# Second routed expert layer: slots inverted by one-hot products and rows gathered per chunk, in place of rows scattered into slots

### Which function is being tuned?

```python
xn = (xf - mu) / jnp.sqrt(var + 1e-05) * ln_gamma + ln_beta
logits = jnp.clip(xn @ Wr.T, -CLAMP, CLAMP)
...
probs = ex / (ex.sum(-1, keepdims=True) + 1e-12)
top_p, top_i = jax.lax.top_k(probs, K)
...
rank = jnp.arange(Sslots, dtype=counts.dtype) - offsets[e_s]
cap = max(1, math.ceil(math.ceil(T * K * CF) / E))
kept = rank < cap
pos = jnp.where(kept, rank, cap)
buf = jnp.zeros((E, cap, D), x.dtype).at[e_s, pos].set(xn[t_s], mode='drop')
gu = jnp.einsum('ecd,efd->ecf', buf, W12)
g, u = (gu[..., :D_FF], gu[..., D_FF:])
h = jax.nn.silu(g) * u
y = jnp.einsum('ecf,edf->ecd', h, W3)
y_slot = y[e_s, jnp.minimum(pos, cap - 1)] * (w_s * kept.astype(x.dtype))[:, None]
out = jnp.zeros((T, D), x.dtype).at[t_s].add(y_slot)
```

### What was edited?

The second routed layer gets a function of its own, `gathered_experts`. Routing goes in two halves of eight tiles. The normalised rows are stored in HBM in token order. For each pair of token and choice, one-hot rows mark the low seven bits of its slot and its block of 128 slots; 32 products of those marks, summed in one PSUM bank, give for each of the 5120 slots the token's number within its tile and the tile's. From that VectorE makes two lists: the pair number of each slot, to which results are scattered, and the token, from which rows are gathered. GpSimd gathers the rows of each chunk with one indirect DMA per 128 slots (40 in all), four chunks ahead, between the scatters of the results (40, as before). The position gathers that ran among the chunks are issued before the rows' (18 at the stage's start, where eight were). The slot buffer of this layer and its clearing are gone. A constant array of the one-hot work is loaded at the stage's start. The weight splits are spread differently: three of them come within the first chunks.

```diff
--- before.py
+++ after.py
...
@@ -1149,6 +1169,497 @@
                     if ch:
                         down(ch - 1)
                 down(chunks - 1)
+
+
+def gathered_experts(nc, tag, g, route, weights, weights_loaded, gates, tokens, prefetch):
+    E, NF, NB, BT, K, cap = 8, 4, 2, 8, 2, L1_CAP
+    with stage(nc, hold=g["held"]) as (stack, sems):
+        sb, ps, sem = alloc(nc, stack, sems)
...
+            @block.gpsimd
+            def _(pool):
+                def gather(ch):
+                    if ch >= 4:
+                        pool.wait_ge(s["rT_ps_ready"], ch - 3)
+                    for a in pieces(ch):
+                        b = block_of(ch, a)
+                        nc.gpsimd.indirect_dma_start(
+                            out=rows[:, ch % 4, a, :], out_offset=None, in_=route.slots_in,
+                            in_offset=bass.IndirectOffsetOnAxis(ap=source[:, b:b + 1], axis=0)
+                            ).then_inc(rows_in[ch % 4], 16)
+
+                def scatter(ch):
+                    pool.wait_ge(s["y_ready"], ch + 1)
+                    for a in pieces(ch):
+                        b = block_of(ch, a)
+                        nc.gpsimd.indirect_dma_start(
+                            out=tokens, out_offset=bass.IndirectOffsetOnAxis(ap=where[:, b:b + 1], axis=0),
+                            in_=y[:, ch % 2, a, :], in_offset=None, bounds_check=K * NT * P - 1, oob_is_err=False
+                            ).then_inc(y_out[ch % 2], 16)
+
+                pool.wait_ge(*route.slots_cleared)
+                prefetch(pool, None)
+                for q in range(4):
+                    pool.wait_ge(copied[q], 16)
+                pool.wait_ge(s["where_ready"], 2)
+                for ch in range(4):
+                    gather(ch)
+                for ch in range(chunks):
+                    if ch + 4 < chunks:
+                        gather(ch + 4)
+                    scatter(ch)
+
...
+                def choose(b):
+                    r = slice(BT * b, BT * b + BT)
+                    dve.wait_ge(s["exp_out"], b + 1)
+                    first_of_max(prob[:, r], b, 0)
+                    step.then(nc.vector.scalar_tensor_tensor(out=lg[:, r], in0=sel[:, 0, r], scalar=-2.0,
+                                                             in1=prob[:, r], op0=ALU.mult, op1=ALU.add))
+                    first_of_max(lg[:, r], b, 1)
+                    nc.vector.tensor_tensor(pick[:, r], sel[:, 0, r], sel[:, 1, r], ALU.add).then_inc(s["sel_ready"], 1)
+
+                def set_slots(b):
+                    r = slice(BT * b, BT * b + BT)
+                    dve.wait_ge(s["ranks_ready"], b + 1)
+                    tt(part[:, :, r], sel[:, :, r], ranks[b].unsqueeze(1).broadcast_to([P, K, BT, E]), ALU.mult)
+                    red(rank[:, :, r], part[:, :, r], ALU.add)
+                    step.then(nc.vector.tensor_scalar(late[:, :, r], rank[:, :, r], float(cap), 1.0e6, ALU.is_gt, ALU.mult))
+                    step.then(nc.vector.scalar_tensor_tensor(out=base[:, :, r], in0=down[:, :, r], scalar=-float(cap),
+                                                             in1=rank[:, :, r], op0=ALU.mult, op1=ALU.add))
+                    step.then(nc.vector.scalar_tensor_tensor(out=slot_no[:, :, r], in0=late[:, :, r],
+                                                             scalar=float(E * cap - 1), in1=base[:, :, r],
+                                                             op0=ALU.add, op1=ALU.add))
+                    step.then(nc.vector.tensor_scalar(low_no[:, :, r], slot_no[:, :, r], P - 1, None, ALU.bitwise_and))
+                    tt(slot[:, :, r], slot_no[:, :, r], low_no[:, :, r], ALU.subtract)
+                    step.then(nc.vector.tensor_copy(low[:, :, r], low_no[:, :, r]))
+
+                def mark(b):
+                    for k in range(K):
+                        r = slice(BT * b, BT * b + BT)
+                        wide = [P, BT, blocks]
+                        tt(of_block[:, 1, k, r], slot[:, k, r].unsqueeze(2).broadcast_to(wide),
+                           slot_const("blocks").unsqueeze(1).broadcast_to(wide), ALU.is_equal)
+                        nc.vector.tensor_scalar(of_block[:, 0, k, r], of_block[:, 1, k, r], slot_const("token"), None, ALU.mult
+                                                ).then_inc(s["step"], 1)
+                        step.n += 1
+                        nc.vector.tensor_tensor(of_low[:, k, r], low[:, k, r].unsqueeze(2).broadcast_to([P, BT, P]),
+                                                iota[:].unsqueeze(1).broadcast_to([P, BT, P]), ALU.is_equal
+                                                ).then_inc(s["hot_ready"], 1)
+                        dve.wait_ge(s["step"], step.n)
+                        nc.vector.tensor_tensor(
+                            of_block[:, 1, k, r], of_block[:, 1, k, r],
+                            slot_const("pair_tile")[:, NT * k + BT * b:NT * k + BT * b + BT].unsqueeze(2).broadcast_to(wide),
+                            ALU.mult).then_inc(s["hot_ready"], 1)
+
+                def set_numbers():
+                    dve.wait_ge(s["table_ready"], 1)
+                    n, m, o = number[:, 0, :], number[:, 1, :], number[:, 2, :]
+                    step.then(nc.vector.tensor_copy(m, table[:, 0:blocks]))
+                    tt(n, table[:, blocks:2 * blocks], m, ALU.add)
+                    step.then(nc.vector.tensor_scalar(m, n, 0.0, 1.0e6, ALU.is_equal, ALU.mult))
+                    nc.vector.scalar_tensor_tensor(out=where[:], in0=m, scalar=-1.0, in1=n, op0=ALU.add, op1=ALU.add
+                                                   ).then_inc(s["where_ready"], 1)
+                    step.then(nc.vector.tensor_scalar(o, n, float(NT * P), float(-NT * P), ALU.is_gt, ALU.mult))
+                    tt(o, o, n, ALU.add)
+                    nc.vector.tensor_scalar(source[:], o, -1.0, 0.0, ALU.add, ALU.max).then_inc(s["where_ready"], 1)
+
+                def split_weights(e):
+                    dve.wait_ge(s["w_hi_ready"], e + 1)
+                    r = slice(e * per, e * per + per)
+                    nc.vector.tensor_tensor(split.w_lo[:, r], weights[:, r], split.w_hi[:, r], ALU.subtract
+                                            ).then_inc(s["w_lo_ready"], 1)
...
+                aggregate()
+                normalise(1)
+                normalise(3)
+                dve.wait_ge(consts_in, 16)
+                nc.vector.tensor_copy(iota[:], slot_const("iota")).then_inc(s["iota_ready"], 1)
+                split_weights(0)
+                split_weights(1)
+                take_logits(0)
+                choose(0)
+                take_logits(1)
+                choose(1)
+                set_slots(0)
+                dve.wait_ge(s["iota_ready"], 1)
+                for q in range(4):
+                    dve.wait_ge(copied[q], 16)
+                mark(0)
+                set_slots(1)
+                mark(1)
+                split_weights(2)
+                set_numbers()
+                set_gates()
+                split_weights(3)
+                split_weights(4)
+                split_rows(0)
+                for ch in range(chunks + 2):
+                    if 0 <= ch - 1 < chunks:
+                        hidden(ch - 1, 0)
+                    if 0 < ch < chunks:
+                        split_rows(ch)
+                    if 0 <= ch - 1 < chunks:
+                        for f in range(1, NF):
+                            hidden(ch - 1, f)
+                    if 0 <= ch - 2:
+                        take_y(ch - 2)
+                    if 1 <= ch <= 3:
+                        split_weights(4 + ch)
...
+                act.wait_ge(s["std_ready"], 1)
+                nc.scalar.activation(rstd[:], rstd[:], ACT.Sqrt).then_inc(s["root_ready"], 1)
+                nc.scalar.activation(warm[:], c("pair_mask")[:, 0:1], ACT.Exp)
+                act.wait_ge(s["rstd_ready"], 1)
+                normalise(0)
+                normalise(2)
+                take_turned(0)
+                act.wait_ge(weights_loaded, 16)
+                round_weights(0)
+                take_turned(1)
+                round_weights(1)
+                take_turned(2)
+                exponential(0)
+                take_turned(3)
+                round_weights(2)
+                take_totals(0)
+                round_weights(3)
+                exponential(1)
+                round_weights(4)
+                take_totals(1)
+                for e in range(5, E):
+                    round_weights(e)
+                take_rows(0)
+                for ch in range(1, chunks + 1):
+                    if ch < chunks:
+                        take_rows(ch)
+                    activate(ch - 1)
...
+                def count_tokens(b):
+                    pe.wait_ge(s["sel_ready"], b + 1)
+                    if b:
+                        pe.wait_ge(s["totals_ready"], b)
```

(92 more changed lines are left out.)

233 lines of the change are left out of this document (added).

### What did one profiled run look like?

How to read it: one execution, slowest core, us unless ns; L and a number is a source line. 1 busy time by engine, 2 the same in 40 slices (tenths; PEclk the granted TensorE clock), 3 DMA queues, 4 the chain that set the end, 5 groups by cost and what they waited for, 6 DMA issues and landing times. The chain is left out here.

```text
span 1003.4 us, 19667 instructions
## 1 busy us (share of the span) xinstructions
PE 813.4 (81%) x7280; PEld 663.8 (66%) x7280; DVE 545.8 (54%) x1461; ACT 407.6 (41%) x893; POOL 356.9 (36%) x402
## 2 busy tenths in 40 slices
PE   3899666985995508999767989389999979959998
PEld 1678464754774407999556856378888847748666
DVE  4478442236794643444381166675555548967732
ACT  0466421223565304444376675432222246644300
POOL 4696252675433671554201054520000057421000
PEclk9799757986897557999766975599999988978958
DMA  8920133120001112220340132000000000000000
GB/s 339 388 93 2 35 104 109 33 67 2 2 3 42 56 45 64 59 56 30 105 174 4 54 95 57 1 1 1 1 0 0 0 2 2 3 1 1 1 10 32
DMA packets 34728, 52.05 MB, mean 52 GB/s; under 512 B 5688, under 2 KB 25807, under 8 KB 33618
## 3 DMA queue, kind: packets, MB, share of 16 engines
q1 hardware_dynamic: 29378, 41.34, 12.1%
q0 software_dynamic: 4608, 8.23, 2.7%
q10 hardware_dynamic: 656, 1.32, 0.3%
HBM read 34.36 MB, written 16.44 MB: 51 GB/s over the span
## 5 line engine op out<-in xcount | busy, mean ns | idle before, releaser
L748 POOL DMA_INDIRECT l_tokens<-y_rows,where x64 | 63.6, 993 | 92.3 <-DVE y_rows L918 60.7
L1354 ACT ACTIVATE l2f_sg<-l2f_ps_g 128x512 f32<-128x512 f32 x64 | 38.2, 599 | 102.6 <-PE l2f_ps_g L171 102.6
L1408 PEld LDWEIGHTS l2f_ps_y<-late_w,l2f_h 128*128 128x128 f32 x512 | 61.9, 191 | 2.4
L1408 PE MATMUL l2f_ps_y<-late_w,l2f_h 128*128 128x128 f32 x512 | 62.1, 275 | 0.0
L1305 DVE SCALAR_TENSOR_TENSOR x<-l2f_ps_y,l2f_gate,x 128x128 f32 (+1 forms) x128 | 37.0, 346 | 36.4 <-PE l2f_ps_y L1408 36.4
L387 POOL MEMSET l3a_vb<- 128x1152 f32 x4 | 4.5, 1172 | 145.7 <-POOLq L99 145.7
L1293 DVE TENSOR_TENSOR l2f_h<-l2f_sg,l2f_ps_u 128x512 f32<-128x512 f32 x64 | 43.6, 686 | 21.7 <-PE l2f_ps_u L171 17.7
L2113 PE MATMUL l2a_ps_k<-l2a_qz,pe_rows 128*64 128x64 f32 x512 | 39.3, 335 | 13.3 <-ACT l2a_khop L2024 8.8
L2295 POOL DMA_INDIRECT pe_rows<-in_rpe,hops x32 | 31.4, 981 | 46.1 <-issue 26.8
L906 DVE TENSOR_TENSOR l1f_work<-l1f_sg,l1f_ps_u 128x384 f32<-128x384 f32 (+1 forms) x64 | 30.5, 485 | 31.6 <-ACT l1f_sg L994 24.2
L2113 PEld LDWEIGHTS l2a_ps_k<-l2a_qz,pe_rows 128*64 128x64 f32 x512 | 36.8, 175 | 14.7 <-issue 14.4
(11 more groups left out here) (488 smaller groups left out, 2347.2 us busy)
## 6 DMA issues: line engine op xcount, KB each, us to landing
l_weights<-in_L_experts SPq DMA_DIRECT2D x1, 6144.0 KB, 30.7
l_weights<-in_L_experts SPq DMA_DIRECT2D x1, 4096.0 KB, 12.9
late_w<-in_L_experts SPq DMA_DIRECT2D x1, 3072.0 KB, 10.4
l_slots_in<-pe_rows SPq DMA_DIRECT2D x1, 2580.0 KB, 39.2
l1f_rows<-l_slots_in SPq DMA_DIRECT2D x16, 129.0 KB, 2.2
l_tokens<-pe_rows SPq DMA_DIRECT2D x1, 2048.0 KB, 43.5
l2a_khop<-l_tokens SPq DMA_DIRECT2D x8, 256.0 KB, 4.5
l2a_work<-max_scratch SPq DMA_DIRECT2D x16, 128.0 KB, 3.1
```

Of the source, the lines that this page charges most:

```text
L748: nc.gpsimd.indirect_dma_start(out=tokens, out_offset=bass.IndirectOffsetOnAxis(ap=where[0:n, ch % 8, a:a + 1], axis=0), in_=y[0:n, ch % 2 ...
L1354: nc.scalar.activation(sg[:, f % 2, :], ps_g[:, f % 2, :], ACT.Silu).then_inc(s["act_ready"], 1)
L1408: mm = nc.tensor.matmul(ps_y[:, e % 2, r], h[:, e % 2, f, r], w_down(e, f), start=f == 0, stop=f == NF - 1)
```

### How long did it take before?

| what | value |
|---|---|
| time, median of 3 runs | 1000.53 us (999.32 to 1006.48) |
| the profiled execution: time, span | 1005.23 us, 1003.4 us |
| mean granted TensorE clock | 0.825 of full speed |
| busy: TensorE, VectorE, ScalarE, GpSimd | 813.4, 545.8, 407.6, 356.9 us |
| stage `l1f`: first instruction, first turn of a chunk, last scatter | 312.85, 379.71, 490.48 us |

### What did the forecast say?

In the second routed layer GpSimd's 32 scatters were taken to bound the routing, then TensorE the chunks. From 1000.5 us, 17 for an earlier first transpose came off and 0.5 for the chunks was added: 984 us, range 977 to 993.

### Faster or slower?

The kernel now needs 2.5% less time.

| | before | after |
|---|---|---|
| time, median, one chip and session | 1003.04 us (999.32 to 1006.48) | 981.02 us (974.94 to 981.99) |
| ratio, 95% interval | | 0.975 (0.9718 to 0.9782) |
| profiled execution: time, span | 1005.23, 1003.4 us | 981.99, 980.1 us |
| mean granted TensorE clock | 0.825 | 0.831 |

The kernel is about 2.5% faster by the ratio; the two medians differ by 22.0 us, 2.2%. The forecast was 984 us (977 to 993), and the median of 981.02 us lies within it.

What follows compares the result with a forecast made beforehand.

Steps and rivals of the forecast that it cites:

- every one at 0.98: Old routing: each of the 32 scatters into slots takes 0.98 us and 0.30 us of issue, the last until 375.9.
- The chain's length: VectorE's routing from the start at 312.88 to the numbers at 356 us, giving a first transpose near 362.5.
- The second half's choice: Routing: the second half's last logits wait behind the first's count, so its choice ends near 338 us.
- a group of marks: Routing: each of four one-hot groups, a 1024-column comparison and three small operations, takes some 2.6 us, 10.4 together.
- the remaining steps up to the list of tokens: Routing: two slot settings of about 2 us; one weight split and the last products bring 354, the numbers 356.
- The last step: End of routing: three gathers of 1.28 us and a landing of 2 to 3 us before the first transpose.
- the gain forecast for this part: Second routed layer, up to the first transpose: near 362.5 us instead of 379.71, 17 us earlier.
- The room on GpSimd in the chunks: Chunk phase: five gathers and five scatters, 12.8 us, fit into two chunks of 13.3; TensorE stays bound, perhaps 1 us lost.
- the four chunks of rows ahead: Chunk phase: four chunks of rows lie ahead, so TensorE is expected to stay the bound, perhaps 1 us lost.
- The slower outcome: Chunk phase: 80 gathers and scatters at 1.9 us each end near 508, kernel about 1017 us; slower chance 0.04.
- The sum: Whole kernel: 1000.5 - 17 + 0.5 = 984 us.
- The removed clearing: Clearing of slots, beside the first attention: off the path, with no term in the sum.

### Why was the prediction right on the time, and where three of its terms were off?

**The main cause** of the 22 us is that the old routing waited for GpSimd, which took 44.6 us for 32 scatters in a row (331.27 to 375.85): 1.28 us each (0.98 and 0.30 of issue), with four of them slowed to between 1.55 and 2.03 us. The forecast had every one at 0.98, but it read the end of the row from the trace, so nothing came of that. In the changed kernel no transfer that depends on the slots is issued until the VectorE chain is done, and three gathers then suffice for TensorE to begin. From the stage's start to the first turn of a chunk (the transposes with which TensorE starts on its rows) it took 66.8 us before and 44.0 after. That GpSimd was the bound is shown from two sides. With the routing in halves but the scatters kept, the slot numbers were complete 12.6 us earlier, and still the first turn came 4.2 us later and the ratio to the kernel before was 1.0031. With the second choices' 16 scatters left out (and so their rows in the slots), the first turn came 9.0 us earlier and the kernel took 992.1 us, 1.25% less than the kernel before beside it. That the gain reached the end of the stage depended on the ten position gathers moved out of the chunks, as told below. The first of the 32 scatters and the last of the slowed ones, in the kernel before:

```profile
331.27 1.02 POOL L737 DMA_INDIRECT l_slots_in<-l1f_xn,l1f_slot  x1 [7.90 <-DVE l1f_slot L843]
...
364.85 2.00 POOL L737 DMA_INDIRECT l_slots_in<-l1f_xn,l1f_slot  x1 [0.30 <-issue]
```

**The halves need the one-hot products.** The forecast named the scatters as the cost and treated the halves as a given. The four combinations separate them, by the time to the first turn: quarters with scatters 66.8 us, halves with scatters 71.0, quarters with one-hot products 51.7, halves with one-hot products 44.0. The one-hot products alone bring 15.1 us; the halves cost 4.2 us while GpSimd is the bound and bring 7.7 once VectorE is. A shorter chain paid only once nothing else held its result back.

**The chain's length was overestimated by 5 us.** VectorE's routing chain was counted step by step, and the forecast was a first turn near 362.5 us; it came at 357.22. The second half's choice ended at 335.4 instead of 338, a group of marks (the one-hot rows of one half and one choice) took 2.28 us instead of 2.6 (1.3 us over four), and the remaining steps up to the list of tokens made up the rest: 350.9 instead of 356. The last step, three gathers and the landing, was sized right (6.5 us forecast, 6.4 measured). So the gain forecast for this part, 17 us, was 22.9 by the stage's own start.

**The room on GpSimd in the chunks was not there.** The step read: five gathers and five scatters, 12.8 us, fit into two chunks of 13.3 us, TensorE stays the bound, perhaps 1 us is lost (0.5 in the sum). The 13.3 us came from the whole chunk part divided by 16, and that part holds the slow clock at its start (granted clock 0.68 between 380 and 390 us) and its tail. Taken turn to turn in the full-clock stretch, two chunks took TensorE 12.8 us in the kernel before, as its own trace shows, so the margin was nothing from the start:

```profile
401.41 0.49 PE L1061 MATMUL l1f_ps_t<-consts,l1f_rows 128*128 128x128 f32 x3
...
414.18 0.49 PE L1061 MATMUL l1f_ps_t<-consts,l1f_rows 128*128 128x128 f32 x3
```

In the changed kernel two chunks take TensorE 12.67 us and GpSimd 12.95, so GpSimd is slightly the slower of the two.

**From the sixth chunk on, the four chunks of rows ahead were not there either.** The prediction counted them as lead. GpSimd takes its transfers in order, and the gathers of the sixth chunk stand behind the first chunk's scatters, which began only at 375.74, when their results were ready. The sixth chunk's rows landed about 1.2 us before they were turned. With 0.3 us lost in every two chunks the lead was used up at the fourteenth chunk, and TensorE waited 0.25 us for the rows of each of the last three. That is little: the chunk part grew by only 1.5 us, 107.8 to 109.3, and 2.47 us of wait for the second chunk's gathers is in it. How little room there was is shown by putting ten position gathers back among the chunks: the chunk part became 12.7 us longer, the full 12.8 us of their transfers, and the kernel took 990.8 us instead of 981.0. So moving them ahead of the rows, into time in which GpSimd idles, carries about half of the result: 12.7 of the 21.4 us by which the stage is shorter, and 1.25 of the 2.5 per cent by the ratios. The slower outcome that the prediction named, gathers and scatters holding each other up on GpSimd at 1.9 us each, did not come, but a full GpSimd that TensorE waits for is the mechanism of this part.

**The sum was right in part by luck.** The forecast gain was 16.5 us; the medians differ by 22.0 and the two spans by 23.3. By the spans, 5.9 us of the gap are the chain (22.9 against 17), 1.9 us lie outside the stage, and the chunk part took 1.0 back (1.5 lost against 0.5). The absolute forecast is only 3 us off because the kernel before measured 1003.0 us beside the new one, and 1000.5 when the forecast was made: that hid nearly half of the error in the gain.

**The removed clearing is worth nothing that can be seen.** The forecast put it off the path. Between 40 and 110 us the share of busy DMA engines fell from 0.23 to 0.12, TensorE was busy 66.75 us before and 66.92 after, and the stage began at 312.88 and 313.27. It was not tried alone, so that it is worth nothing is read from the profiles and not shown by a run.

**What stays open.** The profile after is 1.9 us shorter outside the stage than its code explains. The rest of the program took 512 to 521 us in six profiles, so this is taken as spread, not as an effect; no run was made for it.

### What carries over to other kernels?

When an engine's queue and another engine's chain limit a stage one closely behind the other, take the numbers for both before costing a change: shortening the chain alone did nothing here, shortening the queue alone gave less than half of what was removed, and the shorter chain with the queue out of the way brought the first turn 22.9 us forward. Compare a moved load with the pace of the steady stretch, turn to turn, not with the stage's length divided by its steps; a margin of 0.5 us in 13 was really 0.3 us too little. Count the lead of a queue that is worked off in order by what stands ahead in it: a gather behind a scatter has no more lead than the scatter's results allow. And where a queue becomes full, look for entries that can be issued while it idles: ten such transfers were worth their whole 12.7 us.

### What did the runs show of the hardware?

An indirect transfer of this stage mostly takes 0.94 to 1.04 us of GpSimd and 0.30 us of issue, whether it gathers 128 rows of 512 bytes or scatters 128 rows of 516 bytes, and the gathers land a median of 2.6 us (2.4 to 4.4) after they begin. So the engine's row in the profile ends before the transfer does. The Trainium skill, page "Perfetto Trace Analysis", section "DMA Instruction — SWDGE (GPSIMD)", states the same of DMAs that GpSimd issues: the profile's end of such an instruction is the last descriptor written, not the data moved; by that rule, the trace agrees.

Beside VectorE's weight splits the same instruction took up to twice as long. With the scatters kept and the routing in halves, three scatters that ran under six splits in a row (346.66 to 353.56 us) took 1.99, 1.97 and 1.97 us, those just before and behind them 0.98. The split reads two fp32 tensors, both in SBUF. In this stage of all six profiles every transfer of 1.2 us or more lay beside such a split, of weights or of a chunk's rows, as the gather of 1.80 us at 381.15 in the changed kernel did; a few that lay beside one kept their 1 us, and those beside VectorE's products with one input in PSUM alone did too. The Trainium skill, page "SBUF — State Buffer", section "Who interferes with whom", says that a VectorE instruction with two SBUF inputs contends with a GpSimd instruction that reads SBUF. A transfer with a list of indices in SBUF would be such an instruction; the trace agrees with the slowing, and which port it is no run here shows.
